# Node stage after the attention pass in seven chunks over VectorE and ScalarE, and the attention bias added in the projection

### What does this kernel compute?

```python
def _layernorm(x, axis=-1, eps=1e-05):
    m = jnp.mean(x, axis=axis, keepdims=True)
    v = jnp.var(x, axis=axis, keepdims=True)
    return (x - m) / jnp.sqrt(v + eps)
...
    def _L0_gnn_ref(x, edge_index, W_gat, att_src, att_dst, bias, W_skip):
        ...
        alpha = _segment_softmax(e, dst, N)
        msgs = alpha[:, :, None] * x_proj[src]
        agg = jax.ops.segment_sum(msgs, dst, num_segments=N)
        out = agg.reshape(N, OUT) + bias
        out = out + x @ W_skip.T
        return jax.nn.elu(out)
...
    x = _layernorm(x + _L0_gnn_ref(...), axis=-1)
    x = _layernorm(x + _L1_gnn_ref(...), axis=-1)
    x = _layernorm(x + _L2_gnn_ref(...), axis=-1)
    x = _layernorm(x + _L3_gnn_ref(...), axis=-1)
```

### Which lines change?

The bias row is loaded with the first weights, and TensorE adds it in the projection by a second matmul of one row of ones with the bias row (49 more matmuls of 128 columns). The node stage runs in seven chunks of seven groups (896 elements in each partition), `post` and `replied` taking the place of a request that waits at once. ScalarE squares the rows with the negated mean as its bias, normalises them with a scale and a bias for each row, and writes the first bf16 part. The four instructions by head become one with a broadcast weight. `selfs` lies in `work` and no longer in `TC`.

```diff
@@ setup: loads @@
+            sp.dma_start(rows[:, 0, :], A["L0_bias"].partition_broadcast(P)).then_inc(s_first, 16)
...
@@ setup: projection @@
-                    nc.tensor.matmul(PS[:, 6 + g % 2, 0:2 * P + 2 * H], proj_xT[:, c % 2, g % 2, :], proj_w, start=True, stop=True).then_inc(s_proj, 1)
+                    o = PS[:, 6 + g % 2, 0:2 * P + 2 * H]
+                    nc.tensor.matmul(o, proj_xT[:, c % 2, g % 2, :], proj_w, start=True, stop=False, skip_group_check=True)
+                    nc.tensor.matmul(o[:, P + 2 * H:], ones[0:1, :], rows[0:1, 0, :], start=False, stop=True, skip_group_check=True).then_inc(s_proj, 1)
...
@@ ScalarE @@
             nc.scalar.copy(wts[:, 11:13, :].rearrange("p a b -> p (a b)"), PS[:, 1, 2 * P:4 * P])
             nc.scalar.copy(rows[0:1, 1:3, :].rearrange("p a b -> p (a b)"), PS[0:1, 1, 0:2 * P]).then_inc(s_foldc, 1)
             serve(selfs[:, 3], selfs[:, 3], ACT.Exp)
-            serve(TC, TC, ACT.Exp)
+
+            def rows_at(k):
+                return slice(k * LIN, (k + 1) * LIN)
+
+            def request():
+                requests[0] += 1
+                act.wait_ge(s_areq, requests[0])
+            for n in range(LIN + 1):
+                if n < LIN:
+                    serve(TC[:, rows_at(n), :], TC[:, rows_at(n), :], ACT.Exp)
+                if n:
+                    request()
+                    for g in range((n - 1) * LIN, n * LIN):
+                        ins = nc.scalar.activation(TB[:, g, :], X[:, g, :], ACT.Square, bias=stat[:, 0, g:g + 1])
+                    ins.then_inc(s_arep, 1)
             norm()
             serve(dinv[:], dinv[:], ACT.Sqrt)
+            request()
+            for n in range(LIN):
+                for g in range(n * LIN, (n + 1) * LIN):
+                    ins = nc.scalar.activation(X[:, g, :], X[:, g, :], ACT.Identity, scale=stat[:, 3, g:g + 1], bias=stat[:, 1, g:g + 1])
+                ins.then_inc(s_normed, 1)
+                act.wait_ge(s_normed, n + 1)
+                nc.scalar.copy(part_table(parts)[:, rows_at(n), 0, :], X[:, rows_at(n), :]).then_inc(s_arep, 1)
 
             def scale_sums(u, n):
                 act.wait_ge(s_dev, UNIT * u + n)
...
@@ VectorE @@
                 dve.sem_inc(s_areq, 1)
                 dve.wait_ge(s_arep, asked[0])
 
-            def layernorm(Z, scratch):
-
-                link(v.tensor_reduce(stat[:, 0, :], Z, AX.X, ALU.add))
-                link(v.tensor_scalar(stat[:, 0, :], stat[:, 0, :], 1.0 / P, None, ALU.mult))
-                link(v.tensor_tensor(Z, Z, free(stat[:, 0, :], P), ALU.subtract))
-                link(v.tensor_tensor(scratch, Z, Z, ALU.mult))
-                link(v.tensor_reduce(stat[:, 1, :], scratch, AX.X, ALU.add))
-                link(v.tensor_scalar(stat[:, 1, :], stat[:, 1, :], 1.0 / P, EPS, ALU.mult, ALU.add))
-                ask()
-                link(v.reciprocal(stat[:, 3, :], stat[:, 2, :]))
-                link(v.tensor_tensor(Z, Z, free(stat[:, 3, :], P), ALU.mult))
-
-            def row(n, w=P):
-                return across(rows[:, n, 0:w], G)
-
+            def post():
+
+                asked[0] += 1
+                dve.sem_inc(s_areq, 1)
+                return asked[0]
+
+            def replied(n):
+                dve.wait_ge(s_arep, n)
 
             v.memset(dst_in[:, CH - 1, :], NO_NODE).then_inc(s_fill, 1)
             v.memset(src_in[:, CH - 1, :], 0).then_inc(s_fill, 1)
...
-            dve.wait_ge(s_first, 64)
+            dve.wait_ge(s_first, 80)
...
             link(v.tensor_tensor(selfs[:, 3], selfs[:, 1], selfs[:, 0], ALU.subtract))
             ask()
             link(v.tensor_tensor(ACC[:, :, P:P + H], ACC[:, :, P:P + H], selfs[:, 3], ALU.add))
-            for h in range(H):
-                block_h = TA[:, :, h * C:(h + 1) * C]
-                link(v.tensor_tensor(block_h, block_h, selfs[:, 3, :, h:h + 1].to_broadcast([P, G, C]), ALU.mult))
-            link(v.tensor_tensor(ACC[:, :, 0:P], ACC[:, :, 0:P], TA[:, :, 0:P], ALU.add))
-
-            sums = ACC[:, :, 0:P]
             link(v.tensor_scalar(ACC[:, :, P:P + H], ACC[:, :, P:P + H], 1e-16, None, ALU.add))
             link(v.reciprocal(ACC[:, :, P:P + H], ACC[:, :, P:P + H]))
-            for h in range(H):
-                link(v.tensor_tensor(TC[:, :, h * C:(h + 1) * C], ACC[:, :, h * C:(h + 1) * C], ACC[:, :, P + h:P + h + 1].to_broadcast([P, G, C]), ALU.mult))
-            link(v.tensor_tensor(TC, TC, row(0), ALU.add))
-            link(v.tensor_tensor(TB, TB, TC, ALU.add))
-            link(v.tensor_scalar(TC, TB, 0.0, None, ALU.min))
-            ask()
-
-            link(v.tensor_scalar(TC, TC, -1.0, None, ALU.add))
-            link(v.scalar_tensor_tensor(out=TC, in0=TB, scalar=0.0, in1=TC, op0=ALU.max, op1=ALU.add))
-            dve.wait_ge(s_x, 64)
-            link(v.tensor_tensor(X[:], X[:], TC, ALU.add))
-            layernorm(X[:], TC)
-            dve.sem_inc(s_tabr, 1)
+            link(v.tensor_scalar(dinv[:], count[:], 1.0, None, ALU.add))
             link(v.tensor_scalar(rcount[:], count[:], 1.0, None, ALU.max))
             link(v.reciprocal(rcount[:], rcount[:]))
-            link(v.tensor_scalar(dinv[:], count[:], 1.0, None, ALU.add))
-            ask()
+            dve.wait_ge(s_x, 64)
+
+            def rows_at(k):
+                return slice(k * LIN, (k + 1) * LIN)
+
+            def by_head(tile):
+                return tile.rearrange("p g (h c) -> p g h c", h=H)
+
+            def each_head(weights):
+                return weights.unsqueeze(3).to_broadcast([P, LIN, H, C])
+
+            def attention_rows(k):
+                at = rows_at(k)
+                own, total = TA[:, at, 0:P], ACC[:, at, 0:P]
+                link(v.tensor_tensor(by_head(own), by_head(own), each_head(selfs[:, 3, at, :]), ALU.mult))
+                link(v.tensor_tensor(total, total, own, ALU.add))
+                link(v.tensor_tensor(by_head(total), by_head(total), each_head(ACC[:, at, P:P + H]), ALU.mult))
+                link(v.tensor_tensor(TB[:, at, :], TB[:, at, :], total, ALU.add))
+                link(v.tensor_scalar(TC[:, at, :], TB[:, at, :], 0.0, None, ALU.min))
+
+            def residual_rows(k):
+                at = rows_at(k)
+                link(v.scalar_tensor_tensor(out=TC[:, at, :], in0=TB[:, at, :], scalar=0.0, in1=TC[:, at, :], op0=ALU.max, op1=ALU.add))
+                link(v.scalar_tensor_tensor(out=X[:, at, :], in0=TC[:, at, :], scalar=-1.0, in1=X[:, at, :], op0=ALU.add, op1=ALU.add))
+                link(v.tensor_reduce(stat[:, 0, at], X[:, at, :], AX.X, ALU.add))
+                link(v.tensor_scalar(stat[:, 0, at], stat[:, 0, at], -1.0 / P, None, ALU.mult))
+            exped, squared = {}, {}
+            for n in range(LIN + 2):
+                if n < LIN:
+                    attention_rows(n)
+                    exped[n] = post()
+                if 1 <= n <= LIN:
+                    replied(exped[n - 1])
+                    residual_rows(n - 1)
+                    squared[n - 1] = post()
+                if n >= 2:
+                    replied(squared[n - 2])
+                    link(v.tensor_reduce(stat[:, 1, rows_at(n - 2)], TB[:, rows_at(n - 2), :], AX.X, ALU.add))
+            link(v.tensor_scalar(stat[:, 1, :], stat[:, 1, :], 1.0 / P, EPS, ALU.mult, ALU.add))
+            rooted, inverted = post(), post()
+            replied(rooted)
+            link(v.reciprocal(stat[:, 3, :], stat[:, 2, :]))
+            link(v.tensor_tensor(stat[:, 1, :], stat[:, 0, :], stat[:, 3, :], ALU.mult))
+            replied(inverted)
+            dve.sem_inc(s_areq, 1)
             link(v.reciprocal(dinv[:], dinv[:]))
 
             hid = ACC[:, :, 0:HID]
             x_parts = part_table(parts)
-            link(v.tensor_copy(x_parts[:, :, 0, :], X[:]))
-            link(v.tensor_tensor(sums, X[:], x_parts[:, :, 0, :], ALU.subtract))
-            link(v.tensor_copy(x_parts[:, :, 1, :], sums))
-            link(v.tensor_tensor(x_parts[:, :, 2, :], sums, x_parts[:, :, 1, :], ALU.subtract))
+            for k in range(LIN):
+                at = rows_at(k)
+                replied(inverted + 1 + k)
+                rest_of = ACC[:, at, 0:P]
+                link(v.tensor_tensor(rest_of, X[:, at, :], x_parts[:, at, 0, :], ALU.subtract))
+                link(v.tensor_copy(x_parts[:, at, 1, :], rest_of))
+                link(v.tensor_tensor(x_parts[:, at, 2, :], rest_of, x_parts[:, at, 1, :], ALU.subtract))
+            asked[0] = inverted + LIN
+            dve.sem_inc(s_tabr, 1)
             dve.sem_inc(s_parts, 1)
 
             def neighbour_sums(d, w, node):
```

More of the change, by code:

```diff
@@ L37 @@
 LIN = 7
+SELFS = 7800
 UNIT = 3
@@ L279, in gnn @@
         rest = unit_tile(above, HID)
-        selfs = tc[:, 0:4 * G * H].rearrange("p (k g h) -> p k g h", k=4, g=G)
+        selfs = work[:, SELFS:SELFS + 4 * G * H].rearrange("p (k g h) -> p k g h", k=4, g=G)
```

(7 more changed lines are left out.)

### What does the profiler show before the change?

The page is one execution under the profiler, slowest core; times in us unless marked ns, Lnnn a source line. Parts: engine busy times, 40 slices in busy tenths (PEclk is TensorE's granted clock), DMA queues, the critical chain, the costliest instruction groups (busy, mean ns, idle before and its releaser), DMA issues.

```text
span 5660.3 us, 133100 instructions
## 1 busy us (share of the span) xinstructions
PE 4352.8 (77%) x30664; PEld 3627.1 (64%) x30665; DVE 3274.5 (58%) x10233; ACT 2389.6 (42%) x6892; POOL 3346.8 (59%) x3402
## 2 busy tenths in 40 slices
PE   3588888788878888719999997777777777777774
PEld 2366666666666666608888996666666666666663
DVE  6788888888888888792222344444444444444446
ACT  2344444444444444301221013555555555555556
POOL 4677777777777777500000005777777777777770
PEclk9555555555555555559999998888888888888886
DMA  3344444444444444322224654444444444444443
GB/s 110 96 98 96 99 98 96 98 99 96 99 98 96 97 100 96 76 40 80 85 85 149 222 175 121 110 110 110 108 111 110 111 109 110 109 110 110 111 104 95
DMA packets 558830, 599.12 MB, mean 106 GB/s; under 512 B 321695, under 2 KB 429048, under 8 KB 558569
## 3 DMA queue, kind: packets, MB, share of 16 engines
q1 hardware_dynamic: 450059, 370.81, 23.6%
q0 software_dynamic: 108512, 225.86, 17.4%
HBM read 531.69 MB, written 64.58 MB: 105 GB/s over the span
## 4 chain that ended last, share of the span: by engine, by line
POOL 32%; PE 31%; issue 18%; DVE 11%; DMA 3%; DVEq 3%; ACT 2%; POOLq 1%; SPq 0%; ACTq 0%
POOL work L840 27%; PE PS L1058 13%; PE PS L1031 8%; POOL work L820 4%; PE PS L985 4%; DMA work<-tab_proj,idx 2%; DVE ACC L1753 2%; DVE region L1694 1%; PE PS L1016 1%; PE PS L998 1%; DVEq L885 1%; POOL work L785 1%; ACT X L1280 1%; PE PS L1112 1%; DMA work<-pairs_pad,window_tile 0%
## 5 line engine op out<-in xcount | busy, mean ns | idle before, releaser
L840 POOL DMA_INDIRECT work<-tab_ps,idx x1664 | 1578.3, 948 | 1578.7 <-DMA tab_ps<-region 1071.9
L820 POOL DMA_INDIRECT work<-tab_proj,idx x1664 | 1704.0, 1024 | 524.9 <-issue 487.0
L1031 PE MATMUL PS<-work,X 128*128 128x138 f32 x3328 | 1004.6, 457 | 263.2 <-DVE ACC L1753 257.6
L1031 PEld LDWEIGHTS PS<-work,X 128*128 128x128 f32 x3328 | 798.1, 323 | 450.1 <-DVE ACC L1753 227.5
L1192 PE MATMUL PS<-work,region 128*128 128x128 f32 x3328 | 579.7, 328 | 365.6 <-DVE ACC L2095 284.9
L2078 DVE TENSOR_TENSOR PS<-work,PS 128x512 f32<-128x512 f32 x416 | 289.3, 695 | 967.2 <-DMA work<-tab_ps,idx 920.6
L1192 PEld LDWEIGHTS PS<-work,region 128*128 128x128 f32 x3328 | 500.8, 231 | 407.6 <-DVE ACC L2095 377.5
L985 PE MATMUL PS<-region 128*128 128x98 bf16 x3328 | 742.5, 359 | 3.0
L1058 PE MATMUL PS<-region,work 128*128 128x384 bf16 (+1 forms) x4802 | 561.5, 280 | 131.8 <-DVEq L1942 129.2
L1390 ACT ACTIVATE work<-PS 128x512 f32<-128x512 f32 x416 | 248.4, 597 | 929.1 <-DVE PS L2078 910.5
L1058 PEld LDWEIGHTS PS<-region,work 128*128 128x128 fp8e4 x4802 | 510.6, 158 | 172.4 <-issue 133.4
(11 more groups left out here) (373 smaller groups left out, 5554.3 us busy)
## 6 DMA issues: line engine op xcount, KB each, us to landing
work<-adj SPq DMA_DIRECT2D x147, 784.0 KB, 4.2
X<-place_rows SPq DMA_DIRECT2D x208, 256.0 KB
work<-place_rows SPq DMA_DIRECT2D x208, 256.0 KB
work<-in_edge_attr SPq DMA_DIRECT2D x1664, 32.0 KB
adj<-X SPq DMA_DIRECT2D x416, 98.0 KB, 1.7
work<-tab_proj,idx POOLq DMA_INDIRECT x1664, 2.6
work<-tab_ps,idx POOLq DMA_INDIRECT x1664
gate_rows<-dst_parts SPq DMA_DIRECT2D x49, 192.0 KB
```

Source lines behind the costliest of these rows:

```text
L820: nc.gpsimd.indirect_dma_start(out=rows_in[:, k, 0:XW], out_offset=None, in_=tab_proj, in_offset=bass.IndirectOffsetOnAxis(ap=idx[:, k % U ...
L840: nc.gpsimd.indirect_dma_start(out=edge_got[:, q, PLACE[j], :], out_offset=None, in_=tab_ps, in_offset=bass.IndirectOffsetOnAxis(ap=idx[:, ...
L1031: mm = nc.tensor.matmul(message_bank(j), D[:, k % 8, :], rows_in[:, k, :], start=True, stop=True)
```

### What were the times without the change?

| what | value |
|---|---|
| time, median of 3 runs | 5664.35 us (5663.58 to 5668.07) |
| profiled execution | 5662.48 us, span 5660.3 us |
| busy: PE, DVE, ACT, POOL | 77%, 58%, 42%, 59% |
| 2422 to 2554 us: PE busy, DVE busy, ACT busy | 2.50, 121.71, 8.44 us |
| granted TensorE clock: 2300 to 2422, 2422 to 2554, 2554 to 3026 us | 0.51, 0.50, 0.99 |
| 76 to 155 us (projection): PE busy, DVE busy, ACT busy, granted clock | 47.44, 52.60, 33.97 us, 0.78 |

### What did the forecast say?

The node stage was taken as bound by VectorE alone and wholly on the path; its fall from 123 to about 101 us, 22 us less, against 0 to 2 us lost in the setup, gave 5643 us, range 5635 to 5653 us.

### Faster or slower?

Run time stayed within half a per cent, up by 0.27%.

The kernel became slower: 5681.01 us median (5674.88 to 5685.73, nine runs) against 5664.09 us, a ratio of 1.0027 with a 95% interval of 1.0018 to 1.0036. The profiled execution took 5674.88 us with a span of 5673.1 us, the quickest of the nine, so the trace shows 12.8 us of the loss and not all of the medians' 16.9 us.

The account below looks back on a forecast made before the run.

Parts of the forecast that it names:

- 0 to 2 us lost in the setup: Setup before the edge steps: engines wait for window gathers, VectorE runs some 5 us beyond the last projection; loss 0 to 2 us.
- about 0.4 us more on TensorE: Projection in the setup: each group's extra matmul of half the columns costs this, where the engines wait for the window gathers.
- The node stage: Stage before TensorE's release, bound by VectorE alone and wholly on the path: from 123 us to about 101 us, 22 us less.
- The costs of the chunked instructions: Node stage, 896 elements: full-rate VectorE 1.11 us with its link, double-rate 0.65 us, ScalarE's exponential about 0.95 us.
- The tail on ScalarE: End of the node stage: ScalarE normalises and casts in about 3.4 us a chunk, 24 us, not hidden.
- A chunk on VectorE: Node stage: eight full-rate instructions, one double-rate and a small one, 9.7 us a chunk, 68 us for seven.
- The strongest way to the other side: After the stage: clock returns later after a shorter pause, or attention settles differently; over 22 us lost, about 5690 us; slower 0.04.

### Why was the prediction wrong?

The forecast was 5643 us, 22 us won in the node stage and 0 to 2 us lost in the setup. Measured were 5681 us.

**Main cause: the bias product has one row.** The changed kernel loses 26.2 us before the first edge step (195.03 to 221.19 us), all of it in the projection, whose last group is stored 28.8 us later. With the bias matmuls left out the kernel took 5650.1 us; with them kept but made over 128 rows, 5647.6 us; with one row, 5681.0 us. So 49 more products cost nothing that could be measured, and their one-row weights cost over 30 us. The traces show two things that the one-row products bring. First, the weight loads are held up. In the projection with one-row weights each load of them begins 0.68 us after the loader's last work, when the product ahead is all but done, and the load behind waits 0.2 us again; with 128-row weights the load lies under the product ahead. A pair of groups takes 4.34 us in the one form and 3.29 us in the other at the same pace of the transposes (0.42 us each); over 24.5 pairs that is 25.7 us (an estimate). Second, with one-row products every transpose of the loop ran at that slower pace, while with 128 rows the median was 0.27 us. How much of the loss each of the two makes, and whether the first brings the second, was not told apart. Only one row and 128 rows were run, nothing in between. Sending the one-row product to another PSUM bank, with nothing accumulated, left the time at 5679.8 us, so it is not the accumulation. The Trainium skill (TensorE: Matmul & The Clock Gate, "The mechanism" in Part 3) says that a weight load is pulled ahead of running products when it targets another row group or the background weight buffer; it does not say what a one-row load between full ones does, and here the traces show that it is not hidden.

**The step that failed: "about 0.4 us more on TensorE", absorbed by the waits for the window gathers.** The prediction said that each group's extra product costs TensorE this much, and that the setup loses 0 to 2 us. The price was taken from the columns: half the columns of the projection, half its time. At one pace of the transposes a pair rose by 1.84 us (2.50 to 4.34 us), so 0.92 us a group and 45 us for 49. The slack was real but finite: TensorE stood idle for 31.6 of the 79 us of the loop (76 to 155 us) in the kernel before. And 45 us against 31.6 us is not yet the 28.8 us by which the last store moved. The rest is the pace, which the prediction took as given: the kernel before ran a part of the loop fast (some transposes in 0.27 us), so that its 24.5 pairs cost 47 us of TensorE and not the 61 us that 2.50 us a pair would give, and the changed kernel ran all of it slow, some 14 us more. 45 and 14 less 31.6 is 27 us (an estimate), near the 28.8 us measured. With more work than slack the loop turned from gather-bound to TensorE-bound, and the rest came through to the end. For the 128-row form the forecast of 0 to 2 us would have been right: the last group is stored at 155.5 us against 153.9 us before, and the first edge step starts at 197.0 us against 195.0 us. The Trainium skill (same page, "LDWEIGHTS") has the load's time depend on the columns and not on the contraction rows; the trace agrees for the load alone (0.31 us median with one row and 0.33 us with 128 in the changed kernel), but the time is lost in what the load waits for.

**The node stage: right in kind, the gain too large.** It was said to shrink from 123 to 101 us, by 22 us; the stretch from the end of the attention pass to the dense pass shrank from 132.5 to 120.8 us, by 11.7 us. The costs of the chunked instructions were right (1.09, 0.63, 0.95 us). One term was missed and two were too small:
- The wait for the reloaded X was moved in the diff from the residual, late in the stage, to the front of the first chunk. VectorE stood there for 6.46 us. The prediction did not mention it. With the wait put before the first residual (and no bias product), the kernel took 5642.6 us, its stretch 114.5 us, 18.1 us less than before the change.
- The tail on ScalarE was taken at 3.4 us a chunk and measured 3.67 us: seven normalising activations in place took 2.80 us, where the squares took 2.15 us. That is 2 us over seven chunks.
- A chunk on VectorE was taken at 9.7 us and measured 10.09 us from one chunk to the next (2480.61 to 2490.70 us), 2.7 us over seven. These two make 4.6 us and so cover the 3.9 us between 18.1 and 22 us.

**The strongest way to the other side was the wrong one.** It named a later rise of the clock after a shorter pause. In the traces next to nothing changed behind the release (3106.3 and 3104.5 us to the end), and nothing in the attention pass (2226 us in both).

Without the one-row product and with the late wait the time was 5642.6 us, against 5643 us forecast. That the two agree so closely is in part luck: in that run's trace the stretch of the node stage gains 18.1 us and not 22 us, and the span is 17.0 us shorter (5643.3 against 5660.3 us). That run leaves the bias out; the 128-row product cost nothing measurable, but the two corrections were not run together with the bias kept.

### What carries over to other kernels?

- Price a small product by where its weight load stands: in this stream of 128-row f32 products, a bias added as ones (1 row) times the bias row held up the weight loads on both sides. Padding the contraction to 128 rows (ones times bias/128) gives the same bias and was free here.
- Slack that an engine shows is a sum to be spent: compare the added time per turn, taken where the loop has no waits, with the idle time of the engine that does the work (not of its weight loader: 31.6 us here, not 39.9 us), before calling an addition hidden.
- When a stage is cut into chunks, look where each wait of the old code has gone. A wait that sat late in a serial stage can be put before the first chunk and bind it.

### What did the runs show of the hardware?

- **TensorE stayed at its slower pace through a projection in which its records leave almost no gap** (busy 78.47 of 79 us, 76 to 155 us). The durations of the same row transposes, 128x128 f32, in the kernel before, the changed one, the one with 128 rows and the one-row product in another bank (line, engine, instruction, count: minimum/median/maximum ns, first and last start):

```profile
L947 PE MATMUL PS<-ident,X x49: 272/421/422, 74.2 to 150.6; 128*128 128x128 f32 x49
```

```profile
L950 PE MATMUL PS<-ident,X x49: 417/421/422, 75.0 to 176.8; 128*128 128x128 f32 x49
```

```profile
L950 PE MATMUL PS<-ident,X x49: 272/273/421, 74.8 to 152.9; 128*128 128x128 f32 x49
```

```profile
L950 PE MATMUL PS<-ident,X x49: 421/421/422, 75.1 to 179.1; 128*128 128x128 f32 x49
```

  In both kernels with one-row products not one transpose reached 272 ns; in the kernels without them some or most did. Whether the one-row products keep the clock from rising, or the gaps that they make, was not told apart. Nor was the share of the pace in the loss measured. At the slow pace throughout, and with no wait for the gathers, the 128-row loop would need 3.29 us x 24.5 = 81 us (an estimate), a little more than the 78 us that it took with its waits (77.2 to 155.2 us); the one-row loop took 105 us (77.4 to 182.2 us). So, against a 128-row loop at the same slow pace, the held-up loads add at most some 24 us of the 27 us between the two, and less if waits for the gathers would have stayed in a slow loop.
- **The granted clock of a stretch has to be checked against a duration.** From 100 to 160 us the changed kernel's rows print a granted clock of 1.00, the 2.4 GHz level, with transposes at 0.42 us; the kernel before printed 0.50 at 88 to 92 us. In the attention pass, 400 to 500 us, they print 1.00 for the changed kernel and 0.50 for the one before, and the same 128x98 product takes a median of 359 and 358 ns:

```profile
L990 PE MATMUL PS<-region x152: 350/359/371, 399.8 to 497.7; 128*128 128x98 bf16 x152
```

```profile
L985 PE MATMUL PS<-region x160: 352/358/368, 400.6 to 499.3; 128*128 128x98 bf16 x160
```

  So the higher mean clock of the changed kernel (0.794 against 0.723) is no gain: the printed value was 1.00 in every stretch from the start of the span to its first fall (at 84 to 88 us in the kernel before, at some 920 us in the changed one), at whatever pace the products ran. The Trainium skill (TensorE: Matmul & The Clock Gate, "Seeing it yourself") warns that these clock events are unreliable on this chip, and the trace agrees.
